# Cross-attention and quantized FFN: two context pairs leave the common program, the first late key pair changes its bank and its engine, and ScalarE gets a straight program

## The edit

Statistics and norm of context pairs 10 and 11, and the transpose and gains of pair 10, leave the program that always runs and stand in the branch for `nq` above 5. The transposed keys of pair 8 go to bank 7 instead of bank 5, so TensorE first waits until the projections of pair 9 have been read from bank 7 (`raw_ready`), and makes these transposes ahead of the second score tile. Their high half is written by ScalarE after its second exponential (`last_high`) instead of by VectorE. The value matmuls no longer wait for the low half of pair 8's keys. On the DMA queue the keys of the second quad are issued ahead of w1 and w2, which so also wait for the last scores of the first quad. ScalarE gets its own unrolled program for `nq` = 5, with no loops and without one semaphore increment per exponential.

```diff
--- before.py
+++ after.py
@@ -254,7 +254,7 @@
         pqk = [[bank[2], bank[3]], [bank[6], bank[7]]]
         pv = bank[4].rearrange("p (t h d) -> p t h d", t=2, h=H)
         pk = bank[5].rearrange("p (t g c) -> p t g c", t=2, g=HP)
-        pk_late = [pk, bank[6].rearrange("p (t g c) -> p t g c", t=2, g=HP)]
+        pk_late = [bank[7].rearrange("p (t g c) -> p t g c", t=2, g=HP), bank[6].rearrange("p (t g c) -> p t g c", t=2, g=HP)]
 
         hb = [bank[2], bank[3], bank[6]]
         ut = [b[:, :, :].rearrange("p b c -> p (b c)") for b in (sc[0], heads, sc[1])]
@@ -335,14 +335,16 @@
                 turn(i, L, L, L, L, L, L)
             turn(XP - 4, C, L, L, L, L, L)
             turn(XP - 3, C, C, L, L, L, L)
-            turn(XP - 2, C, C, C, L, L, L)
-            turn(XP - 1, C, C, C, C, L, L)
+            turn(XP - 2, None, C, C, L, L, L)
+            turn(XP - 1, None, None, C, C, L, L)
             finish(XP - 1, L)
 
         def projections_left(engine, nq, turn, finish):
 
             C = "context"
             with engine.If(nq > XP // 2 + 1):
+                turn(XP - 2, C, None, None, None, None, None)
+                turn(XP - 1, C, C, None, None, None, None)
                 turn(XP, C, C, C, C, C, None)
                 turn(XP + 1, C, C, C, C, C, C)
                 with engine.Fori(XP // 2 + 1, nq - 1) as n:
@@ -412,11 +414,12 @@
             stage_keys(0, 0, 0, True)
             sp.wait_ge(s["kl_ready"], XP)
             sp.wait_ge(s["ql_ready"], XP)
-            sp.wait_ge(s["z_ready"], nq * 2 + 2)
+            stage_keys(0, 1, 1)
+            sp.wait_ge(s["ss_ready"], nq * 4)
             sp.sem_inc(s["passed"], 1)
             sp.dma_start(w1raw.rearrange("p (j d) -> p j d", j=J), w1.rearrange("(j p) d -> p j d", p=P)).then_inc(s["w_ffn"], 16)
             sp.dma_start(w2raw.rearrange("p (k n) -> p k n", k=KD), w2.rearrange("(k p) n -> p k n", p=P)).then_inc(s["w_ffn"], 16)
-            for i in range(1, XP // 2):
+            for i in range(2, XP // 2):
                 stage_keys(0, i, i)
             sp.wait_ge(s["kl_ready"], nq * 2)
             sp.sem_inc(s["passed"], 1)
@@ -688,7 +691,7 @@
                     gamma_product()
                 if isinstance(i, int) and i == XP - 4:
                     count_context()
-                if isinstance(i, int) and i == XP - 2:
+                if isinstance(i, int) and i == XP - 2 and c:
                     key_bias()
 
             first_projections(dve, turn, finish)
@@ -837,8 +840,12 @@
                 src = pk_late[i].rearrange("p t g c -> p g t c")
                 dve.wait_ge(s["qkt_ready"], n + 1)
                 settle(n)
-                e.tensor_copy(slots[:, :, :, 0, :], src).then_inc(s["kc_ready"], 1)
-                dve.wait_ge(s["kc_ready"], i + 1)
+                if i == 0:
+                    dve.wait_ge(s["kh_ready"], n + 1)
+                    settle(n)
+                else:
+                    e.tensor_copy(slots[:, :, :, 0, :], src).then_inc(s["kc_ready"], 1)
+                    dve.wait_ge(s["kc_ready"], 1)
                 e.tensor_tensor(slots[:, :, :, 1, :], src, slots[:, :, :, 0, :], ALU.subtract).then_inc(s["kl_ready"], 1)
 
             def unit_with_rows(nq, b, c, hp):
@@ -1240,9 +1247,29 @@
                 if isinstance(i, int) and i == 0:
                     act.wait_ge(s["scale_ready"], 2)
 
-            nq = projections(act, turn, finish)
-            evacuate(nq * 2 - 1, H, 1)
-            square(nq * 2 - 1, H, 1)
+            first_projections(act, turn, finish)
+            quads = quads_of(act)
+            look = unsafe(act)
+
+            def settle(value):
+
+                if not isinstance(value, int):
+                    act.sem_inc(s["passed"], 1)
+
+            def over(low, high, body):
+
+                if isinstance(high, int):
+                    for i in range(low, high):
+                        body(i)
+                else:
+                    with act.Fori(low, high) as i:
+                        body(i)
+
+            def last_high(nq):
+
+                act.wait_ge(s["qkt_ready"], nq * 2 - 1)
+                settle(nq)
+                a_.activation(kk[:, :, bass.ds(nq * 4 - 4, 2), 0, :], pk_late[0].rearrange("p t g c -> p g t c"), ACT.Copy).then_inc(s["kh_ready"], 1)
 
             def weights_rounded(w, half):
 
@@ -1258,7 +1285,7 @@
 
             def exponential(n, i, j):
                 act.wait_ge(scores_ready[j], n + 1)
-                act.sem_inc(s["passed"], 1)
+                settle(n)
                 a_.activation(prob[:, j, :, :], sc[(j + 1) % 2][:, :, :], ACT.Exp, bias=kb[:, bass.ds(i * QUAD + j, 1)]).then_inc(exp_done[j], 1)
 
             def exponentials(n, i):
@@ -1277,39 +1304,63 @@
                 last.then_inc(s["xd_ready"], 1)
 
 
-            act.wait_ge(s["kb_ready"], 1)
-            with act.Fori(0, nq) as i:
-                exponentials(i, i)
-            exponentials(nq, 0)
-            weights_rounded(0, 0)
-            exponential(nq + 1, 1, 0)
-            exponential(nq + 1, 1, 1)
-            weights_rounded(0, 1)
-            exponential(nq + 1, 1, 2)
-            weights_rounded(1, 0)
-            exponential(nq + 1, 1, 3)
-            weights_rounded(1, 1)
-            with act.Fori(2, nq - 2) as i:
-                exponentials(nq + i, i)
-            for w in range(2):
-                exponential(nq * 2 - 2 + w, nq - 2 + w, 0)
-                exponential(nq * 2 - 2 + w, nq - 2 + w, 1)
-                weights_t(w, 0)
-                exponential(nq * 2 - 2 + w, nq - 2 + w, 2)
-                exponential(nq * 2 - 2 + w, nq - 2 + w, 3)
-                weights_t(w, 1)
-            with act.Fori(0, NCH - 1) as c:
-                for hp in range(HP):
-                    b = c * HP + hp
-                    first = nq * (b + HP)
-                    exponentials(first, 0)
-                    for j in range(QUAD):
-                        exponential(first + 1, 1, j)
-                        if j == 1:
-                            heads_t(b)
-                    with act.Fori(2, nq) as i:
-                        exponentials(first + i, i)
-                    rows_t(b)
+            def first_two_units(nq):
+
+                over(1, nq, lambda i: exponentials(i, i))
+                exponentials(nq, 0)
+                weights_rounded(0, 0)
+                exponential(nq + 1, 1, 0)
+                exponential(nq + 1, 1, 1)
+                weights_rounded(0, 1)
+                exponential(nq + 1, 1, 2)
+                weights_rounded(1, 0)
+                exponential(nq + 1, 1, 3)
+                weights_rounded(1, 1)
+                over(2, nq - 2, lambda i: exponentials(nq + i, i))
+                for w in range(2):
+                    exponential(nq * 2 - 2 + w, nq - 2 + w, 0)
+                    exponential(nq * 2 - 2 + w, nq - 2 + w, 1)
+                    weights_t(w, 0)
+                    exponential(nq * 2 - 2 + w, nq - 2 + w, 2)
+                    exponential(nq * 2 - 2 + w, nq - 2 + w, 3)
+                    weights_t(w, 1)
+
+            def unit(nq, b):
+
+                first = nq * (b + HP)
+                exponentials(first, 0)
+                for j in range(QUAD):
+                    exponential(first + 1, 1, j)
+                    if j == 1:
+                        heads_t(b)
+                over(2, nq, lambda i: exponentials(first + i, i))
+                rows_t(b)
+
+            with act.If(quads + look < XP // 2 + 2):
+                fixed = XP // 2 + 1
+                evacuate(fixed * 2 - 1, H, 1)
+                square(fixed * 2 - 1, H, 1)
+                act.wait_ge(s["kb_ready"], 1)
+                exponential(0, 0, 0)
+                exponential(0, 0, 1)
+                last_high(fixed)
+                exponential(0, 0, 2)
+                exponential(0, 0, 3)
+                first_two_units(fixed)
+                for b in range(HP * (NCH - 1)):
+                    unit(fixed, b)
+            with act.Else():
+                nq = quads
+                projections_left(act, nq, turn, finish)
+                evacuate(nq * 2 - 1, H, 1)
+                square(nq * 2 - 1, H, 1)
+                last_high(nq)
+                act.wait_ge(s["kb_ready"], 1)
+                exponentials(0, 0)
+                first_two_units(nq)
+                with act.Fori(0, NCH - 1) as c:
+                    for hp in range(HP):
+                        unit(nq, c * HP + hp)
 
             def center(n, j):
                 act.wait_ge(s["h_ps"], n * J + j + 1)
@@ -1653,8 +1704,6 @@
                     if first:
                         wait(pe, "heads_done", unit)
                     if first and isinstance(unit, int) and unit == 0:
-                        pe.wait_ge(s["kl_ready"], nq * 2 - 1)
-                        settle()
                         pe.wait_ge(s["vlo_ready"], nq * 2)
                         settle()
                     values(hp, n, i, 0, first, False)
```

(4 more changed lines are left out.)

## The computation

```python
def _L0_xattn_ref(x, latents, mask, ...):
    xn = layernorm(x, ln_x_g, ln_x_b)
    ln = layernorm(latents, ln_l_g, ln_l_b)
    q = ln @ W_q
    kv = jnp.concatenate([xn @ W_kv, ln @ W_kv], axis=1)
    ...
    qn = rmsnorm(q, q_gamma) * SCALE
    kn = rmsnorm(k, k_gamma)
    sim = jnp.einsum('bhid,bhjd->bhij', qn, kn)
    sim = jnp.where(full_mask[:, None, None, :], sim, neg)
    attn = softmax(sim)
    out = jnp.einsum('bhij,bhjd->bhid', attn, v)
    return out @ W_out + b_out
...
x = x + _L0_xattn_ref(ctx_1024, _layernorm(x, axis=-1), mask_BxS2_bk0, ...)
x = x + _L0_ffn_ref(_layernorm(x, axis=-1), w1, conv_w, conv_b, w2)
```

## Baseline

| what | value |
|---|---|
| median of 3 runs | 446.03 us |
| the profiled execution, its own time | 446.62 us |
| its span | 444.8 us |
| busy: TensorE, VectorE, ScalarE, GpSimd | 92%, 86%, 70%, 19% |
| 60 to 70 us, busy TensorE / VectorE / ScalarE | 8.28 / 9.79 / 5.66 us of 10 |
| 80 to 90 us, the same | 6.59 / 9.74 / 4.21 us of 10 |
| 150 to 200 us, the same | 49.71 / 42.98 / 32.61 us of 50 |
| granted TensorE clock, 60 to 90 us | 1.00 |
| w1 and w2 (1 MB each): issued at, landed after | 78.83 and 79.26 us; 5.7 and 8.3 us |

### Its profile

The page is one execution under the profiler, slowest core; times in us unless marked ns, Lnnn a source line. Parts: engine busy times, 40 slices in busy tenths (PEclk is TensorE's granted clock), DMA queues, the critical chain, the costliest instruction groups (busy, mean ns, idle before and its releaser), DMA issues.

```text
span 444.8 us, 14226 instructions
## 1 busy us (share of the span) xinstructions
PE 409.3 (92%) x5918; PEld 277.0 (62%) x5918; DVE 383.0 (86%) x615; ACT 310.9 (70%) x360; POOL 84.6 (19%) x119
## 2 busy tenths in 40 slices
PE   1999987699999999999999999999999986899976
PEld 1666655366667666676676666666666653576764
DVE  4489999998978879879889879889879899999995
ACT  2456766475797867667666766756756677999985
POOL 2175555670000120010111000102001010212110
PEclk9999999999999999999999999999999996999999
DMA  7700020611111111111211201201111000000102
GB/s 224 209 1 1 1 72 1 214 39 49 62 41 46 62 38 50 61 39 46 65 38 38 74 29 47 67 32 50 38 37 50 3 1 4 0 26 24 49 25 72
DMA packets 27587, 22.52 MB, mean 51 GB/s; under 512 B 7232, under 2 KB 27268, under 8 KB 27524
## 3 DMA queue, kind: packets, MB, share of 16 engines
q1 hardware_dynamic: 26112, 21.59, 15.1%
q10 hardware_dynamic: 1412, 0.01, 0.2%
HBM read 6.91 MB, written 2.10 MB: 20 GB/s over the span
## 4 chain that ended last, share of the span: by engine, by line
PE 46%; DVE 32%; ACT 13%; issue 6%; DMA 3%; ACTq 0%; SPq 0%; POOL 0%; DVEq 0%; POOLq 0%
DVE arena L715 17%; PE sc L1623 10%; PE heads L1640 5%; ACT arena L1262 4%; PE heads L1641 4%; PE heads L1642 4%; PE heads L1449 3%; PE sc L1729 3%; ACT qq L1340 2%; PE by L1528 2%; PE sc L1460 2%; DMA kst<-kk 2%; ACT qq L1348 2%; ACT kk L1329 1%; ACT kk L1318 1%
## 5 line engine op out<-in xcount | busy, mean ns | idle before, releaser
L1262 ACT ACTIVATE arena<-sc,kb 128x1024 f32<-128x1024 f32 x160 | 169.9, 1113 | 77.0 <-PE sc L1623 77.0
L715 DVE SCALAR_TENSOR_TENSOR arena<-arena 128x1024 bf16<-128x1024 f32 x160 | 192.4, 1233 | 31.7 <-ACT arena L1262 31.6
L1640 PEld LDWEIGHTS heads<-v,arena 128*128 128x128 bf16 x1280 | 117.0, 97 | 41.3 <-issue 26.7
L1640 PE MATMUL heads<-v,arena 128*128 128x65 f16 x1280 | 130.9, 194 | 5.0 <-DVE arena L715 3.1
L1641 PE MATMUL heads<-v,arena 128*128 128x64 f16 x1280 | 129.9, 195 | 0.0
L1642 PE MATMUL heads<-v,arena 128*128 128x65 f16 x1280 | 129.3, 192 | 0.0
L1623 PE MATMUL sc<-qs,kst 64*128 64x512 f16 x960 | 118.0, 378 | 3.7 <-DVE kk L657 1.6
L1641 PEld LDWEIGHTS heads<-v,arena 128*128 128x128 bf16 x1280 | 118.8, 97 | 0.1
L1642 PEld LDWEIGHTS heads<-v,arena 128*128 128x128 bf16 x1280 | 118.8, 99 | 0.0
L1623 PEld LDWEIGHTS sc<-qs,kst 64*128 64x128 f16 x960 | 40.0, 94 | 49.6 <-issue 5.0
L493 POOL TENSOR_TENSOR ss<-ss,halves 128x16 f32<-128x16 f32 (+1 forms) x10 | 27.4, 2739 | 24.5 <-DVE ss L635 24.5
(11 more groups left out here) (213 smaller groups left out, 604.6 us busy)
## 6 DMA issues: line engine op xcount, KB each, us to landing
kst<-kk SPq DMA_DIRECT2D x80, 128.0 KB, 2.0
xs<-in_x SPq DMA_DIRECT2D x8, 256.0 KB, 6.7
qs<-qq SPq DMA_DIRECT2D x16, 128.0 KB, 2.0
out<-cbuf SPq DMA_DIRECT2D x7, 256.0 KB, 2.1
xs<-in_ctx SPq DMA_DIRECT2D x6, 256.0 KB, 7.4
xs<-in_L_ffn_w SPq DMA_DIRECT2D x1, 1024.0 KB, 5.7
cbuf<-in_L_ffn_w SPq DMA_DIRECT2D x1, 1024.0 KB, 8.3
arena<-in_L_xattn_W_kv SPq DMA_DIRECT2D x2, 256.0 KB, 4.7
```

Of the source, the lines that this page charges most:

```text
L715: e.scalar_tensor_tensor(out=rest[:, j, :, :], in0=prob[:, j, :, :], scalar=SHRINK, in1=probh[:, j, :, :], op0=ALU.mult, op1=ALU.subtract) ...
L1262: a_.activation(prob[:, j, :, :], sc[(j + 1) % 2][:, :, :], ACT.Exp, bias=kb[:, bass.ds(i * QUAD + j, 1)]).then_inc(exp_done[j], 1)
L1640: t_.matmul(o, hi, row[:, 0:OW], start=first and sub == 0, stop=False, skip_group_check=True)
```

## Forecast, written ahead of the run

VectorE was taken to set the pace from 60 to 90 us; 1.6 us from the pairs and about 0.7 from cast and keys made 2.3 us, giving 443.7 us, range 442.2 to 445.2.

## On the chip

The kernel needs nearly the same time, 0.26% less.

The changed kernel takes 445.29 us (median of 20 executions, 444.63 to 446.05), the kernel before, in its own 20, 446.47 us (444.87 to 447.53). The ratio is 0.9974, with a 95% interval of 0.9965 to 0.9983: about 1.2 us faster, half of the 2.3 us that were forecast (counted from 446.03 us), and the time is just above the forecast range. The profiled execution took 445.84 us, its span is 444.0 us.

A forecast was written before the change was run, and what follows sets the result against it.

The forecast's parts named there:

- The pairs: 1.6 us: Ahead of attention, taking pairs 10 and 11 off VectorE lets the first scores and VectorE's next steps start 1.6 us earlier.
- I count nothing net beyond the cast: At pair 8's high half, VectorE's 0.68 us cast goes to ScalarE; a lost 1.2 us wait brings nothing more.
- the cast and the keys together: At the start of attention, pair 8's cast leaving VectorE and the second quad's earlier keys save about 0.7 us.
- The second quad's keys: TensorE's 1.3 us wait there goes, adding only in part; weights leave about 3.5 us later, landing at 91 to 92 us.
- ScalarE's straight program saves little: ScalarE's unrolled program gains little, since TensorE is busy 49.71 of 50 us from 150 to 200 us.
- Carried to the end unchanged: Behind the first quads, the gain won earlier reaches the kernel's end unchanged.

## Afterwards

### Why the prediction was right in direction and wrong in size

The forecast was 443.7 us, 2.3 us faster, from 442.2 to 445.2. Measured were 445.29 us against 446.47 us. The direction was right; the size was not, and the time lies just above the range. That the direction held is in part luck: it rests on a gain from ScalarE's straight program, which the forecast put at next to nothing.

The main cause of the outcome: the two pairs that left the program bring 1.45 us, and the start of attention takes 1.42 us of it back, since the second score tile behind the transposes costs 2.27 us there and the rest of the change brings only 0.85. What is left in the traces are the 0.81 us that come with ScalarE's straight program. With only the pairs moved the kernel took 444.89 us, 0.33% less than before, as much as with the whole change within the intervals. With ScalarE's loops put back and all the rest kept it took 446.99 us, a ratio of 1.0006 against the kernel before, so nothing was left. With only TensorE's order put back in the changed kernel it took 443.67 us, 0.58% less than before: close to the forecast.

- **The pairs: 1.6 us.** Right, within 0.2 us. VectorE's 3.5 us of work on them shrink to 1.45 us, since it now waits for GpSimd's root (0.39 and 0.77 us in the two turns) and for ScalarE. By itself this gave 1.5 us of time.
- **The order and the copy on ScalarE: "I count nothing net beyond the cast".** This is the step that failed, and with it the 0.7 us forecast for the cast and the keys together, which came out as a loss of 1.42 us. The prediction saw that the second score tile stands behind the transposes and that VectorE must wait for ScalarE's copy, and set both against a wait of 1.2 us that goes. But they add up. VectorE norms pair 8, TensorE waits 1.73 us for that, the transposes and the second tile follow, ScalarE's second exponential starts 2.34 us late, the copy stands behind it in ScalarE's program, and VectorE, the busiest engine of this stretch, stands still for 2.20 us. The stretch from the first score to the first weight sum went from 19.59 to 21.01 us; with the second tile first again, and the copy still on ScalarE, it took 18.74 us and VectorE had no gap. So the copy does no harm by itself; behind a late second exponential it put a wait of 2.20 us in the place of 0.68 us of work. How much the new order would cost with the cast kept on VectorE was not run.
- **The clock was not foreseen.** Behind gaps of 1.46 and 1.73 us the granted clock fell to 0.50, the level of 1.2 GHz, from about 79 to 82 us, and 18 matmuls took 3.59 us. By the Trainium skill, "TensorE: Matmul & The Clock Gate", section "What's actually happening", a gate passes half or all of the pulses by how busy the engine has been, 1.2 or 2.4 GHz; this trace agrees. Yet it was not the main cost: with the gap filled by 12 more matmuls the clock stayed at 1.00 in both traces, VectorE still stood still for 1.34 us, and the stretch took 20.58 and 20.80 us instead of 21.01, against 18.74 us with the second tile first. VectorE did go on 0.86 us earlier, but 0.61 us of that were lost again in its next steps, which ran longer for a reason that no run shows. The kernel with the filled gap took 447.58 us, more than its two traces account for, which stays open too; what the clock costs is so far bounded by two traces alone.
- **The second quad's keys.** Right that their wait goes and that the weights then come due at the third quad. The weights left at 83.51 us, 4.7 us later instead of 3.5, and the third quad's keys took 5.81 us; TensorE waited 0.47 us. By the Trainium skill, "DMA: Bandwidth & Descriptors", section "Two DMAs through the same engine are not ordered", the descriptors of one queue start in order within one DMA engine; the 5.81 us against a median of 2.0 agree with keys that queue behind the weights. With w2 behind those keys the wait was gone, but VectorE, whose first sum waits for both weights, waited 1.70 us for w2 and the kernel took 447.15 us.
- **"ScalarE's straight program saves little": wrong.** It was argued from the stretch in which TensorE is busy 49.71 of 50 us. In the first unit TensorE is not full, and there an exponential lies on the chain, which starts 0.02 us instead of 0.20 us behind its scores; a quad takes 6.40 instead of 6.57 us. That gives 0.32 us in two quads. Another 0.39 us come between 150 and 286 us, the stretch that begins with those 50 us of a nearly full TensorE, so the argument did not hold there either; through which wait, no run shows. From the first weight sum to 286 us the five traces with the straight program take 188.5 to 188.6 us and the three with loops 189.3 to 189.4 us: 0.8 us. The times say 1.4 us for putting the loops back, each kernel taken relative to the kernel before, with an interval from 0.5 to 2.4 us if the ends of the two intervals are set against each other.
- **"Carried to the end unchanged": not contradicted.** The last 158 us scatter by 1.4 us between traces, so a single pair of traces can't show a gain of 1 us at its end. The two shortest, 157.58 us with the second tile first and 157.64 us with w2 later, are those in which the clock's fall between 365 and 380 us was about half as long as in the others. The sums here rest on stretches and on medians.

### What to carry to other kernels

When an instruction moves to another engine, follow where it stands in that engine's program: its result comes when everything ahead of it there is done, and an engine that runs in order pays the whole wait, not the saved instruction. Keep the work that feeds a chain ahead of work that waits for a busy engine, even if that work is short. Loops and semaphore increments on an engine that is far from busy can still cost where its instructions lie on the chain; look for a sequencer step between the wait and the work. And compare traces from a common event, since two executions differed by up to 1.7 us before the change could act.

### What the runs showed of the hardware

- With ScalarE's program in loops and with a semaphore increment per exponential, a waiting exponential of the first unit started 0.20 us behind the end of its scores, with a step of ScalarE's sequencer between; in the straight program it started 0.02 us behind it.
- The granted clock fell in all three traces with gaps of 1.46 and 1.73 us around 0.82 us of matmuls (the changed kernel, with w2 later, and with loops), and not in the three with a first gap of 1.46 or 1.59 us, a second of 0.77 to 0.99 us, and 1.56 us of matmuls between them (the kernel before, with the pairs moved alone, and with the second tile first). With the gap filled, the stretch to the first weight sum was 0.2 to 0.4 us shorter.
- One and the same program, that with the filled gap, started its statistics of pair 9 at 57.86 us in one execution and at 59.59 us in another.
